# Field pairs of a DLRM: twelve quads of each pass with batch rows on partitions, summed by ScalarE

### Which function is being tuned?

```python
e = jnp.stack([tbl_0[ids[:, 0]], ..., tbl_31[ids[:, 31]]], axis=1)   # (1024, 32, 64)
rows, cols = np.triu_indices(32, k=1)                                # 496 pairs
p, q = e[:, rows, :], e[:, cols, :]
pij = jnp.einsum('bpe,dpe,bpd->bp', p, kernel, q)                    # kernel (64, 496, 64)
z = pij @ W.T + b                                                    # W (256, 496)
h = jnp.concatenate([z, dense_ctx], axis=1)                          # dense_ctx (1024, 16)
h = jnp.maximum(h @ W_top1 + b_top1, 0.0)
h = jnp.maximum(h @ W_top2 + b_top2, 0.0)
y = h @ W_top3
```

### What was edited?

Of the 124 steps of a pass 24 become "B" steps: those with blocks 4 and up against the blocks 0 and 1. For these the embeddings are the stationary operand and the kernels the moving one, so that batch rows lie on the partitions of the product. VectorE multiplies with the gathered rows as they are (`xb`, kept in two sets of slots), in one instruction a tile, into one of two buffers `bprod`. ScalarE sums each 64 columns by a copy with an accumulator output, 16 a tile, from three tiles later on and four of them for each tile. Four small matmuls for each 128 rows at the end of the last quarter of a pass transpose these sums into `acc`. B steps stand in six places of a pass. Blocks of the second pass are no longer transposed by TensorE but take the way of the later passes. The biases are folded behind the last product and not before tile 40. Gather slots for the other blocks are 7 instead of 8, and the load into `xt` of a 256-row block follows directly on its store.

```diff
+B_FIRST = 4
+B_PLACES = (2, 6, 10, 13, 17, 20)
+B_FIELDS = 4
...
         for m in range(n - n % 2):
-            steps.append(("R", m, n, (2 * n, (2 * m, 2 * m + 1)), (2 * n + 1, (2 * m, 2 * m + 1))))
+            other = n >= B_FIRST and 2 * m < B_FIELDS
+            (b_steps if other else steps).append(
+                ("B" if other else "R", m, n, (2 * n, (2 * m, 2 * m + 1)), (2 * n + 1, (2 * m, 2 * m + 1))))
...
+    out, quads = [], []
+    for u in range(len(steps) // 4 + 1):
+        for b, place in enumerate(B_PLACES):
+            if place == u:
+                out += b_steps[4 * b:4 * b + 4]
+                quads += [len(steps) // 2 + 2 * b, len(steps) // 2 + 2 * b + 1]
+        out += steps[4 * u:4 * u + 4]
+        quads += [2 * u, 2 * u + 1][:len(steps[4 * u:4 * u + 4]) // 2]
+    return out, quads
...
+BPRODS = 2
...
-GSLOTS = 8
+GSLOTS = 7
...
-TURNED = 2 * BLOCKS
+TURNED = BLOCKS
...
+B_RATE, B_LAG = 4, LAG
+B_PARTS_AT, parts = {}, []
+for i in range(NM):
+    parts += [(i - B_LAG, part) for part in range(16 if i >= B_LAG and is_b(i - B_LAG) else 0)]
+    B_PARTS_AT[i], parts = parts[:B_RATE], parts[B_RATE:]
+B_PARTS_AT[NM - 1] += parts
...
-FOLD_BIAS_AT = 40
...
             for b in range(TURNED, NB):
                 move_out(b)
-                if b > TURNED:
-                    move_in(b - 1)
-                if (b - 1) % BLOCKS == BLOCKS - 1:
-                    load_dense((b - 1) // BLOCKS - 1)
+                behind = int(tiles_in(b) == 1)
+                if b - behind >= TURNED and tiles_in(b - behind) == tiles_in(b):
+                    move_in(b - behind)
+                if b % BLOCKS == 0 and b // BLOCKS >= 2:
+                    load_dense(b // BLOCKS - 2)
...
-                for s in range(k):
+                for j in range(2 if is_b(i) else 0):
+
+                    s, at = (first, P * j) if k == 2 else (first + 2 * j, 0)
+                    for h in range(2):
+                        mm = pe.matmul(t_ps[:, i % TBUFS, h, 256 * j:256 * (j + 1)],
+                                       xt[64 * h:64 * h + 64, STEPS[s][2], XT_AT[p] + at:XT_AT[p] + at + P],
+                                       kres[64 * h:64 * h + 64, s * P:(s + 2) * P], start=True, stop=True)
+                for s in range(0 if is_b(i) else k):
...
+                if g in QUARTER_END and q == QUARTERS - 1:
+                    pe.wait_ge(b_summed, b_macros_until(p))
+                    tiles = rows // P
+                    for t in range(tiles):
+                        for col in range(4):
+                            mm = pe.matmul(acc[32 * col:32 * col + 32, 0:rows], b_sums[:, p % 2, t, 32 * col:32 * col + 32],
+                                           wide[:, P * (1 - t):P * (1 - t) + rows],
+                                           start=(t == 0 and not GROUPS[g]), stop=(t == tiles - 1))
                 mm.then_inc(summed, 1)
...
+                if is_b(i):
+                    if i == min(b for b in B_MACROS if MACROS[b][0] == p):
+                        for b in range(p * BLOCKS, p * BLOCKS + B_BLOCKS):
+                            dve.wait_ge(block_in[SLOT[b]], landed(b))
+                    dve.wait_ge(t_ready, i + 1)
+                    n = B_NUMBER[i]
+                    if n >= BPRODS:
+                        dve.wait_ge(b_summed, n - BPRODS + 1)
+                    to, t = (x.rearrange("p h (j c) -> p (h j) c", j=k // 2)
+                             for x in (bprod[:, n % BPRODS, :, :], t_ps[:, i % TBUFS, :, :]))
+                    nc.vector.tensor_tensor(to, t, factors(i, 0, k), ALU.mult).then_inc(prod_ready, 1)
+                    return
...
-                if i == FOLD_BIAS_AT:
-                    fold_bias()
                 multiply(i)
+
+            fold_bias()
...
+            def sum_b(i, part):
+
+                p, first, k = MACROS[i]
+                n = B_NUMBER[i]
+                h, j, m, half = part // 8, part // 4 % 2, part // 2 % 2, part % 2
+                s, t = (first + m, j) if k == 2 else (first + 2 * j + m, 0)
+                row = pij_row(s, h, half) % P
+                if n == 0 and part == 0:
+                    act.wait_ge(b_sums_clear, 3)
+                if part == 0:
+                    act.wait_ge(prod_ready, i + 1)
+                x = bprod[:, n % BPRODS, h, 256 * j + 128 * m + 64 * half:256 * j + 128 * m + 64 * half + 64]
+                last = nc.scalar.activation(x, x, ACT.Copy, accum_out=b_sums[:, p % 2, t, row:row + 1])
+                if part == 15:
+                    last.then_inc(b_summed, 1)
...
+                for b, part in B_PARTS_AT.get(i, ()):
+                    sum_b(b, part)
```

More of the change, by code:

```diff
@@ L25 @@
 HALVES = BATCH // HALF
+B_FIRST = 4
+B_PLACES = (2, 6, 10, 13, 17, 20)
+B_FIELDS = 4
 def steps_of_a_pass():
-    steps = []
+    steps, b_steps = [], []
     def extra(kind, w):
@@ L54, in steps_of_a_pass @@
             steps += [extra("Y", n // 4 - 1), extra("Z", n // 4 - 1)]
-    return steps + [extra("Y", 3), extra("Z", 3)]
-STEPS = steps_of_a_pass()
+    steps += [extra("Y", 3), extra("Z", 3)]
+    assert len(b_steps) == 4 * len(B_PLACES)
+    out, quads = [], []
[7 more added lines that the diff above has]
+    return out, quads
+STEPS, QUADS = steps_of_a_pass()
 NSTEPS = len(STEPS)
-assert NSTEPS == FIELDS * (FIELDS - 1) // 8
+assert NSTEPS == FIELDS * (FIELDS - 1) // 8 and sorted(QUADS) == list(range(NSTEPS // 2))
 MACROS = [(p, s, HALF // PASS_ROWS[p]) for p in range(NPASS) for s in range(0, NSTEPS, HALF // PASS_ROWS[p])]
@@ L70, with is_b, last_macro, b_macros_until @@
 QUARTERS = 4
-Q_STEPS = 32
+Q_QUADS = 16
 GROUP = 4
 LAG = TBUFS
+def is_b(i):
+    return STEPS[MACROS[i][1]][0] == "B"
+B_MACROS = [i for i in range(NM) if is_b(i)]
+B_NUMBER = {i: b for b, i in enumerate(B_MACROS)}
+SUM_MACROS = [i for i in range(NM) if not is_b(i)]
+SUM_NUMBER = {i: n for n, i in enumerate(SUM_MACROS)}
+BPRODS = 2
 def quarter_of(i):
     p, s, _ = MACROS[i]
-    return p, s // Q_STEPS
+    return p, QUADS[s // 2] // Q_QUADS
+def last_macro(p):
+    return max(i for i in range(NM) if MACROS[i][0] == p)
+def b_macros_until(p):
+    return sum(1 for i in B_MACROS if MACROS[i][0] <= p)
 def groups():
     out = []
-    for _, members in itertools.groupby(range(NM), quarter_of):
+    for key, members in itertools.groupby(SUM_MACROS, quarter_of):
         members = list(members)
@@ L88, in groups, with slot_of @@
         cuts = [len(members) * k // n for k in range(n + 1)]
-        out += [members[a:b] for a, b in zip(cuts, cuts[1:])]
+        out += [(key, members[a:b]) for a, b in zip(cuts, cuts[1:])]
+        if key[1] == QUARTERS - 2 and quarter_of(SUM_MACROS[-1])[1] == key[1]:
+            out.append(((key[0], QUARTERS - 1), []))
     return out
-GROUPS = groups()
+GROUP_QUARTERS, GROUPS = zip(*groups())
 GROUP_OF = {i: g for g, members in enumerate(GROUPS) for i in members}
[L95 to L99, removed]
+QUARTER_END = [g for g in range(len(GROUPS)) if GROUP_QUARTERS[g:g + 1] != GROUP_QUARTERS[g + 1:g + 2]]
+SUMS_AT = [members[-1] + LAG if members else last_macro(p) + LAG + 1 for (p, _), members in zip(GROUP_QUARTERS, GROUPS)]
+SUMS_BEHIND = {at: g for g, at in enumerate(SUMS_AT) if at < NM}
+assert all(quarter_of(b) == (MACROS[b][0], QUARTERS - 1) for b in B_MACROS)
+SUMS_LEFT = [g for g, at in enumerate(SUMS_AT) if at >= NM]
+assert len(SUMS_BEHIND) + len(SUMS_LEFT) == len(GROUPS)
+assert all(g in QUARTER_END for g in SUMS_LEFT) and len(SUMS_LEFT) <= 2
 assert max(map(len, GROUPS)) + LAG <= PRODS
 def pij_row(s, h, half):
-    quad = s // 2
+    quad = QUADS[s // 2]
     return P * (quad // 16) + 32 * (2 * (s % 2) + h) + 2 * (quad % 16) + half
 FREE_ROW, FREE_ROWS = 28, DENSE // 4
-assert pij_row(NSTEPS - 1, 0, 1) % 32 == FREE_ROW - 1
+assert max(pij_row(s, 0, 1) for s in range(NSTEPS)) == P * (QUARTERS - 1) + 64 + FREE_ROW - 1
 NB = NPASS * BLOCKS
-GSLOTS = 8
+GSLOTS = 7
+B_BLOCKS = B_FIELDS // 2
+def slot_of(b):
+    p, n = b // BLOCKS, b % BLOCKS
+    if n < B_BLOCKS:
+        return GSLOTS + B_BLOCKS * (p % 2) + n
+    return (p * (BLOCKS - B_BLOCKS) + n - B_BLOCKS) % GSLOTS
+SLOT = [slot_of(b) for b in range(NB)]
+BEFORE_IN_SLOT = [max((a for a in range(b) if SLOT[a] == SLOT[b]), default=None) for b in range(NB)]
 def tiles_in(b):
@@ L121, in landed @@
 def landed(b):
-    return sum(32 * tiles_in(i) for i in range(b % GSLOTS, b + 1, GSLOTS))
+    return sum(32 * tiles_in(i) for i in range(b + 1) if SLOT[i] == SLOT[b])
 def needs(i):
@@ L141 @@
 FOLDED = max(e for e, (kind, _) in enumerate(EVENTS) if kind != "x") + 1
-def last_macro(p):
-    return max(i for i in range(NM) if MACROS[i][0] == p)
 YSLOTS = 4
@@ L156, in event_places @@
 def event_places():
-    lead, each = 5.5, 1.25
+    lead, each, way = 5.5, 1.25, 6.5
     lands, at = [], lead
@@ L164, in event_places @@
         lands.append(at)
-    before, pre, post, e, now = {}, {}, {}, 0, 8.0
+    before, pre, post, e, pe, dve = {}, {}, {}, 0, 8.0, 8.0
```

(119 more changed lines are left out.)

### What does the profiler show before the change?

One profiled execution on the slowest core, in us unless ns is written; L12 is line 12 of the kernel. 1 busy time (PEld: TensorE's weight loads), 2 busy tenths in 40 slices (PEclk: granted clock), 3 DMA queues, 4 the chain that ended last, 5 costly groups with the idle time before them and its releaser, 6 DMA issues.

```text
span 433.1 us, 11854 instructions
## 1 busy us (share of the span) xinstructions
PE 414.0 (96%) x5140; PEld 297.0 (69%) x5140; DVE 304.9 (70%) x319; ACT 82.7 (19%) x199; POOL 243.0 (56%) x260
## 2 busy tenths in 40 slices
PE   5579999989999999899999999999999999999997
PEld 3348999656777766677777667777776799965442
DVE  0127777777878898879889998889999888850000
ACT  1232305130030032112000603030005011201222
POOL 5777777777777777777777777777770000000000
PEclk9889999999999999999999999999999999999999
DMA  6897111111112333434334433344342100000000
GB/s 193 302 316 267 28 30 31 26 24 30 28 25 41 77 76 77 81 74 86 75 76 82 88 74 77 78 81 93 79 77 56 35 5 4 3 2 2 0 0 1
DMA packets 64246, 30.35 MB, mean 70 GB/s; under 512 B 50913, under 2 KB 57905, under 8 KB 64194
## 3 DMA queue, kind: packets, MB, share of 16 engines
q1 hardware_dynamic: 55458, 20.14, 18.4%
q0 software_dynamic: 8192, 8.40, 9.9%
q10 hardware_dynamic: 544, 1.05, 0.7%
HBM read 24.32 MB, written 5.25 MB: 68 GB/s over the span
## 4 chain that ended last, share of the span: by engine, by line
PE 90%; DMA 2%; POOL 2%; issue 2%; DVE 2%; ACT 1%; SPq 1%; ACTq 0%; DVEq 0%
PE t_ps L430 51%; PE acc L448 26%; PE t_ps L475 10%; POOL gathered L382 2%; PE tp L401 2%; DMA gathered<-tbl_dram,idx 1%; PE tp L406 1%; DVE prod L535 1%; SPq L335 1%; DMA idx<-ids_dram 1%; ACT xt L570 1%; DMA xt<-squares_dram 1%; PE t_ps L504 0%; DVE b_fold L544 0%; ACT w_eff L570 0%
## 5 line engine op out<-in xcount | busy, mean ns | idle before, releaser
L535 DVE TENSOR_TENSOR prod<-t_ps,xt 128x1024 f32<-128x1024 f32 (+1 forms) x248 | 272.1, 1144 | 73.9 <-PE t_ps L430 69.5
L382 POOL DMA_INDIRECT gathered<-tbl_dram,idx x256 | 242.8, 948 | 81.0 <-issue 76.5
L430 PE MATMUL t_ps<-xt,kres 64*128 64x256 f32 (+1 forms) x2480 | 237.3, 342 | 6.1 <-ACT xt L570 3.8
L430 PEld LDWEIGHTS t_ps<-xt,kres 64*128 64x128 f32 x2480 | 197.7, 188 | 45.4 <-issue 23.8
L448 PE MATMUL acc<-prod,sel 128*32 128x256 f32 (+1 forms) x2480 | 120.7, 339 | 0.0
L448 PEld LDWEIGHTS acc<-prod,sel 128*32 128x32 f32 x2480 | 69.6, 110 | 42.0 <-issue 8.7
L570 ACT ACTIVATE mixed<-xt 64x256 f32<-64x256 f32 (+2 forms) x140 | 55.4, 395 | 33.0 <-DMA xt<-squares_dram 26.0
L570 ACT ACTIVATE pij<-acc 128x256 f32<-128x256 f32 (+1 forms) x20 | 6.8, 341 | 200.9 <-PE acc L448 200.9
L475 PE MATMUL t_ps<-pij,w_eff 128*128 128x512 f32 x64 | 28.0, 595 | 0.0
L535 DVE TENSOR_TENSOR prod<-t_ps,mixed 128x1024 f32<-128x1024 f32 (+1 forms) x20 | 20.1, 1003 | 7.5 <-PE t_ps L430 4.0
L475 PEld LDWEIGHTS t_ps<-pij,w_eff 128*128 128x128 f32 x64 | 12.0, 190 | 14.7 <-issue 14.5
(11 more groups left out here) (13 smaller groups left out, 12.7 us busy)
## 6 DMA issues: line engine op xcount, KB each, us to landing
kres<-kres_dram SPq DMA_DIRECT2D x9, 768.0 KB, 6.2
gathered<-tbl_dram,idx POOLq DMA_INDIRECT x256
squares_dram<-turned SPq DMA_DIRECT2D x128, 32.0 KB
xt<-squares_dram SPq DMA_DIRECT2D x32, 128.0 KB
squares_dram<-turned SPq DMA_DIRECT2D x64, 16.0 KB
xt<-squares_dram SPq DMA_DIRECT2D x16, 64.0 KB
pij<-w_pair_dram ACTq DMA_DIRECT2D x1, 512.0 KB, 4.1
pij<-w_dram ACTq DMA_DIRECT2D x1, 512.0 KB, 5.2
```

What stands on the lines that cost most here:

```text
L382: pool.indirect_dma_start(out=gathered[b % GSLOTS][:, t, DIM * half:DIM * (half + 1)], out_offset=None, in_=tables[f], in_offset=bass.Indi ...
L430: mm = pe.matmul(t_ps[:, i % TBUFS, h, s * rows:(s + 1) * rows], kres[64 * h:64 * h + 64, (first + s) * P:(first + s + 1) * P], xt[64 * h: ...
L535: last = nc.vector.tensor_tensor(to[:, :, s:s + at, :], t[:, :, s:s + at, :], factors(i, s, at), ALU.mult)
```

### How long did it take before?

| | |
|---|---|
| median of three runs | 434.67 us (434.23 to 435.65) |
| profiled execution, its own time | 434.91 us |
| its span | 433.1 us |
| busy: TensorE / VectorE / ScalarE / GpSimd | 414.0 / 304.9 / 82.7 / 243.0 us |
| 200 to 300 us of the span: TensorE / VectorE / ScalarE busy | 100.0 / 90.0 / 17.0 us |
| 385 us to the end: TensorE / VectorE busy | 45.2 / 1.3 us |
| TensorE transposes of gathered blocks | 48, together 9.7 us |
| 256 indirect gathers on GpSimd | 242.8 us busy, 81.0 us idle before them |
| granted TensorE clock, mean | 0.992 |

### What was expected?

TensorE was taken to bound the kernel from the second pass on; alone it would end 25 us earlier, near 410. Gains of 2 us in first, second and last pass and 2 to 3 in two middle ones made near 10: 425 us, between 413 and 440.

### What happened to the run time?

Run time went up by 0.75%.

The changed kernel takes 438.43 us (435.72 to 440.19), against 434.83 beside it: a ratio of 1.0075, 95% interval 1.0047 to 1.0104. It is slower, by 3.6 us in the medians and 3.3 by the ratio. The profiled execution has a span of 437.3 us (before 433.1).

A forecast was written before the change was run, and what follows sets the result against it.

The forecast's parts named there:

- the forecast gain of 10: Whole kernel: the gains booked for all passes sum to near 10 us, giving 425 us.
- The wait of the second pass: Second pass: waits up to 10 us for blocks, block 7 landing near 88, yet gains perhaps 2 us net.
- the trip through DRAM: Second pass: the blocks' way through DRAM adds about 6 us where TensorE wants block 7 near 84.
- a gain of 4 (2 for each pass): First two passes: the first gains 2 us and the second perhaps 2 us net.
- The gain of the B tiles in the first two passes: Tiles whose row sums leave TensorE save about 0.47 us each; first and second pass gain 2 us each, transposes included.
- Dropping TensorE's transposes: Second pass: its 32 transposes leave TensorE, some 6 us.
- The later passes: Two middle passes gain 2 to 3 us each (TensorE needs 81 us, VectorE 82, where 86 were taken), the last 2.
- the way named for the other side: Slower case, chance 0.20: ScalarE can't keep up with its sums, VectorE waits for its two buffers, about 455 us.
- a part of 0.42 us: ScalarE's 64-column sum, 0.25 us expected; at 0.42 with the accumulator read, 12 tiles of a pass need 81 us.
- The tail: End of the kernel: stays as it was, the folded biases hiding behind its six banks.

### Why was the prediction wrong?

The forecast was 425 us, between 413 and 440; 438.4 was measured, inside the range, but slower than before where faster was forecast; that it lies in the range is no merit of the reasoning.

**Main cause.** The kernel became slower because the second pass's blocks now go through VectorE, SyncE and DRAM and reach `xt` too late. With this way alone and no B tiles (the tiles whose row sums ScalarE makes) the kernel took 440.1 us, against 435.3 for the kernel before beside it. With three of the four stores of each such block left out, and B tiles, it took 427.5 us instead of 438.4, 7.8 us less than the kernel before and near the forecast gain of 10, though with data left out. But the way over DRAM is not the only thing that can spoil the change. With it taken back and the B tiles kept the kernel took 436.8 us, still not faster.

**The wait of the second pass, the step that failed.** The prediction set the arrival of blocks by the gathers, 5.1 us apart, plus about 6 us for the trip through DRAM, saw a wait of up to 10 us, and still let the second pass gain 2 us; no sum in it leads from the one to the other. The gathers did come at 5.0 us, but the trip was not 6 us. The first block was turned by VectorE at 57.5 us, 9.7 us after its last gather was issued, at its fixed place in VectorE's program. From there one queue, SyncE's, set the pace: 2.5 us to issue four stores, 1.4 to 3.3 us until they have landed, 0.33 us for the load, one block after the other. From load to load that is 4.4 to 5.8 us, 5.2 in the mean up to the fifth block and 5.0 up to the ninth, the pace of the gathers, so the late start was never made good. The fifth block, turned at 70.25, was loaded 14.6 us later; the eighth, which the forecast had at TensorE near 94 (88 and the trip), was loaded at 99.3. TensorE waited 12.3 us for loads. Up to the second pass's last `pij` copy the kernel lost 9.5 us where a gain of 4 (2 for each pass) was booked: a miss of 13.5 us, as large as the difference between forecast and result.

**The gain of the B tiles in the first two passes, too large.** With one store for each of those blocks, the kernel with B tiles reached the end of the second pass 0.5 us before the one without them. Dropping TensorE's transposes did pay there: without B tiles and with one store that point came at 170.6 us, against 172.6 before.

**The clock, not counted.** Waiting let TensorE's clock fall to 1.2 GHz; the same eight product records took 2.08 us in place of 1.14. It fell again near 107 us, and the slow groups cost about 5 us together, an estimate from their rows. The mean granted clock was 0.977 of full, 0.992 before. The Trainium skill ("TensorE: Matmul & The Clock Gate", Part 1) says that a gate halves the clock when the array has been little busy; the trace agrees, with TensorE having idled 3.52 us before the first slow group.

**The later passes, right in direction, too large in the middle.** They were forecast to gain 2 to 3 us for each of two middle passes and 2 for the last, since VectorE would need 82 us in a pass of 86 and TensorE 81. Measured: 87.3 to 85.0, 85.8 to 85.0 and 48.3 to 46.1 us. The last pass gave its 2 us. The middle ones gave 2.2 and 0.8 us, and of the 2.2 us 1.3 are a wait for a load that the kernel before had there. Neither engine fits its sum: VectorE was busy for 77.2 us of a middle pass and not 82, because products in a row overlap and come every 1.15 us instead of 1.212. TensorE was busy for 83.8 of 85.0 us and not 81, with 4.9 us in which its weight loads stood waiting for VectorE. That the two wait for each other is read from these waits; no run changed VectorE's work to test it. Three products in a row, in the timeline of VectorE of the changed kernel (start us, length us):

```profile
226.44 3.45 DVE L658 TENSOR_TENSOR prod<-t_ps,xt 128x1024 f32<-128x1024 f32 x3
```

**ScalarE, the way named for the other side, did not happen.** The danger seen was a part of 0.42 us. A part is two records, 242 ns for the copy and 188 ns to read the accumulator, but they overlap and a new part begins every 0.24 us. With 7 of 16 sums left out the kernel took 437.4 us, only 1.1 less. So the kernel ended slower, which had a chance of 0.20, but by another way than the one named.

**The tail, right:** 39.1 us behind the last `pij` copy in both, with the biases folded late.

**What stays open.** How much of the 10.9 us is issue time on SyncE and how much the stores' own traffic, and what an earlier first turn alone would give; no run separates these. And the new order of tiles is not free in the second pass either: with TensorE's transposes put back under it the second pass took 99.9 us instead of 91.6. The waits seen there are 2.6 us of TensorE for gathers and 5.3 us of TensorE for VectorE, which waited for a buffer that ScalarE's sums free.

### What carries over to other kernels?

Before work is moved off a bottleneck engine onto a route over DRAM, add up everything that one queue does for one item, its issues and the landing that it waits for, and compare that with the time between items: at 5.0 to 5.2 against 5.0 us there is no slack, and a late start is not made good. When items go through several in-order queues, look for a wait that leads back to the item before. Here, with each load moved behind the next block's stores, the fifth block was loaded 5 us earlier, and yet the kernel took 449.2 us, 10.8 more: those stores hung on a VectorE transpose, and that on products that needed the load before.

### What did the runs show of the hardware?

A ScalarE copy with an accumulator output gives two records, 242 and 188 ns for 64 columns, that overlap, so that one is begun every 0.24 us. The timeline of ScalarE in the changed kernel:

```profile
199.38 0.24 ACT L750 ACTIVATE bprod<-bprod 128x64 f32<-128x64 f32 x1
199.53 0.19 ACT L750 ACTIVATION_READ_ACCUMULATOR bprod<-bprod 128x1 f32 x1
199.62 0.24 ACT L750 ACTIVATE bprod<-bprod 128x64 f32<-128x64 f32 x1
```

A store of 32 partitions in pieces of 128 bytes (32 KB) holds SyncE's queue for about 0.6 us (four in 2.53 us; alone, after a wait, 0.58 us). A load of 128 KB holds it for 0.33 us where SyncE has waited just before it, and for 0.60 us where it follows directly on four stores. The same load of `xt` in the changed kernel, and with the loads behind the next block's stores (start us, length us):

```profile
84.83 0.33 SPq L426 DMA_DIRECT2D xt<-squares_dram  x1
```

```profile
103.72 0.60 SPq L426 DMA_DIRECT2D xt<-squares_dram  x1
```

So the time of an issue does not follow from its shape alone; why it differs no run here shows.
